# Padding columns, the order of VectorE's streams and sums, and GpSimd's row additions in a two-lane convolution scan

## The edit

The planes lose their two zero columns per image (`K` is 34, not 36), and the two outer blocks of each stream leave out the columns in which they would read zeros. Block 1, which covers every column, comes first and starts the accumulation. `last_difference` and `end_streams` of a lane, which stood between the two lanes' sums, now stand with the other streams of that lane: the difference before `last_streams`, the end streams after it. The sums of lane 0 and lane 1 follow each other, after all streams of both. GpSimd's addition for lane 0 waits for the end streams of lane 1 in the next step, that for lane 1 for lane 0's sums.

```diff
-    K = U + BLOCKS - 1
+    K = U
...
-        D = (PLANE - 1, 2 * PLANE - 1, 0, PLANE, 2 * PLANE)
+        D = (PLANE, 2 * PLANE, 1, PLANE + 1, 2 * PLANE + 1)
...
                 if step + 1 < STEPS:
-                    pool.wait_ge(ends_ready[1] if lane else middle_ready[1], step + 2)
+                    pool.wait_ge(y1_ready[0] if lane else ends_ready[1], step + 2)
...
             def blocks_of(bank, i, stream, images, first, end, onto=False):
-                for t in range(BLOCKS):
-                    last = products(by_image(bank[:, 0:S])[:, images, 0:end - first], w[:, i, t, :],
-                                    by_image(stream)[:, images, t + first:t + end],
-                                    not onto and t == 0, t == BLOCKS - 1)
+                for t in (1, 0, 2):
+                    lo, hi = max(first, 1 - t), min(end, U + 1 - t)
+                    last = products(by_image(bank[:, 0:S])[:, images, lo - first:hi - first], w[:, i, t, :],
+                                    by_image(stream)[:, images, lo + t - 1:hi + t - 1],
+                                    not onto and t == 1, t == BLOCKS - 1)
                 return last
...
                 dve.wait_ge(e2_ready[lane], step + 1)
+                if step:
+                    dve.wait_ge(ends_done[lane], step)
...
             def row_begins(lane, step):
                 input_row(lane, step)
                 first_streams(lane, step)
+                last_difference(lane, step)
                 last_streams(lane, step)
+                end_streams(lane, step)
 
             def row_ends(step):
-                outer_outputs(0, step)
-                inner_outputs(0, step)
-                last_difference(0, step)
-                last_difference(1, step)
-                end_streams(0, step)
-                end_streams(1, step)
-                outer_outputs(1, step)
-                inner_outputs(1, step)
+                for lane in LANES:
+                    outer_outputs(lane, step)
+                    inner_outputs(lane, step)
                 for c in CHAINS:
                     small_statistics(c, step)
...
             first_streams(0, LEAD)
             variance_eps(1, 0)
+            last_difference(0, LEAD)
             last_streams(0, LEAD)
+            end_streams(0, LEAD)
```

## What the kernel has to compute

```python
# x: (64, 128, 36, 100) f32; kernel: 9 taps, 128 -> 128 channels; bias: (128,)
def _L0_conv_ref(x, kernel, bias):
    w = jnp.transpose(kernel[:, :, 0, :], (2, 0, 1))
    def conv_row(row):
        return jax.lax.conv_general_dilated(row, w, window_strides=(1,), padding=[(4, 4)],
                                            dimension_numbers=('NCH', 'OIH', 'NCH'))
    def step(carry, x_row):
        inp = x_row + carry
        out = jax.nn.relu(conv_row(inp) + bias[None, :, None])
        return (out, out)
    x_rows = jnp.transpose(x, (2, 0, 1, 3))
    _, outs = jax.lax.scan(step, jnp.zeros_like(x_rows[0]), x_rows)
    return jnp.transpose(outs, (1, 2, 0, 3))

x = x + _L0_conv_ref(_gn(x), kernel, bias)     # _gn: group norm, 32 groups of 4 channels
```

## Where the time went without the edit

| | |
|---|---|
| time, median of 3 | 2064.23 us (2063.59 to 2065.5) |
| profiled execution: its time, span | 2064.77 us, 2063.0 us |
| PE (matmul) busy | 1985.0 us, 96% |
| DVE busy | 1846.3 us, 89% |
| ACT busy | 1602.9 us, 78% |
| POOL busy | 555.1 us, 27% |
| PE in the chain of work that ended last | 93% |
| mean of one weight load (PEld) | 188 to 190 ns |
| PE busy, granted clock from 400 to 800 us | 399.90 of 400.00 us, 1.00 |

### Profiler output for the unedited kernel

One profiled execution on the slowest core, in us unless ns is written; L12 is line 12 of the kernel. 1 busy time (PEld: TensorE's weight loads), 2 busy tenths in 40 slices (PEclk: granted clock), 3 DMA queues, 4 the chain that ended last, 5 costly groups with the idle time before them and its releaser, 6 DMA issues.

```text
span 2063.0 us, 28137 instructions
## 1 busy us (share of the span) xinstructions
PE 1985.0 (96%) x8806; PEld 1646.0 (80%) x8806; DVE 1846.3 (89%) x3444; ACT 1602.9 (78%) x2910; POOL 555.1 (27%) x301
## 2 busy tenths in 40 slices
PE   1599999999999999999999999999999999999998
PEld 0478888888888888888888888888888888888887
DVE  5889999999999999999999999999999999999997
ACT  6788998997888878987798889888656665666553
POOL 1022222222222222222222222222222222222222
PEclk6799999999999999999999999999999999999999
DMA  9946655566556545665565655566223423342322
GB/s 389 366 145 193 209 180 177 193 214 218 179 177 202 172 146 170 205 192 174 167 200 190 192 162 168 175 190 221 96 96 129 159 96 112 126 145 96 120 96 72
DMA packets 220627, 356.30 MB, mean 173 GB/s; under 512 B 8384, under 2 KB 203968, under 8 KB 220480
## 3 DMA queue, kind: packets, MB, share of 16 engines
q1 hardware_dynamic: 220480, 354.51, 52.4%
HBM read 236.52 MB, written 117.96 MB: 172 GB/s over the span
## 4 chain that ended last, share of the span: by engine, by line
PE 93%; DVE 2%; DMA 2%; ACT 1%; issue 1%; SPq 0%; DVEq 0%; POOLq 0%; POOL 0%; ACTq 0%
PE y_ps L421 55%; PE one_ps L421 19%; PE minus_ps L421 19%; DMA xr<-in_x 2%; DVE bn L707 1%; ACT xn L536 1%; ACT unused L584 1%; DVE z L810 0%; DVE e L820 0%; ACT unused L593 0%; DVE y_ps L796 0%; DVE part L782 0%; ACT positive L564 0%; SPq L302 0%; DVE y_ps L786 0%
## 5 line engine op out<-in xcount | busy, mean ns | idle before, releaser
L411 POOL TENSOR_TENSOR xr<-positive,xr 128x800 f32<-128x800 f32 (+1 forms) x292 | 544.9, 1866 | 1503.0 <-DVE middle L831 1095.3
L421 PE MATMUL y_ps<-ends,w 128*128 128x264 f32 (+1 forms) x3504 | 795.9, 382 | 1.9 <-DVE ends L845 1.9
L536 ACT ACTIVATE xn<-xr,norm 128x102 f32<-128x102 f32 x1520 | 776.5, 585 | 4.5 <-DVE norm L769 4.5
L421 PEld LDWEIGHTS y_ps<-ends,w 128*128 128x128 f32 x3504 | 651.7, 188 | 122.2 <-issue 2.8
L421 PE MATMUL y_ps<-e,w 128*128 128x272 f32 (+1 forms) x1752 | 446.2, 390 | 10.7 <-DVE e L820 6.3
L421 PE MATMUL one_ps<-middle,w 128*128 128x272 f32 (+1 forms) x1752 | 446.0, 390 | 6.6 <-ACT plus_one L548 6.6
L421 PE MATMUL minus_ps<-middle,w 128*128 128x272 f32 (+1 forms) x1752 | 444.3, 389 | 0.0
L421 PEld LDWEIGHTS y_ps<-e,w 128*128 128x128 f32 x1752 | 328.0, 189 | 82.4 <-DVE e L820 10.0
L561 ACT ACTIVATE positive<-y_ps 128x272 f32<-128x272 f32 (+1 forms) x292 | 155.6, 533 | 304.2 <-DVE z L810 288.6
L421 PEld LDWEIGHTS one_ps<-middle,w 128*128 128x128 f32 x1752 | 328.6, 190 | 77.4 <-issue 7.1
L810 DVE SCALAR_TENSOR_TENSOR z<-y_ps,xn 128x864 f32<-128x864 f32 (+1 forms) x284 | 296.4, 1044 | 102.4 <-PE y_ps L421 99.0
(11 more groups left out here) (65 smaller groups left out, 688.1 us busy)
## 6 DMA issues: line engine op xcount, KB each, us to landing
xr<-in_x SPq DMA_DIRECT2D x96, 1200.0 KB, 8.8
out<-xr SPq DMA_DIRECT2D x95, 1200.0 KB, 6.4
stat_in<-in_x SPq DMA_DIRECT2D x116, 900.0 KB, 5.6
xr<-in_x SPq DMA_DIRECT2D x12, 900.0 KB, 12.7
out<-xr SPq DMA_DIRECT2D x3, 400.0 KB, 3.7
xr<-in_taps SPq DMA_DIRECT2D x1, 576.0 KB, 15.1
bias_col<-in_bias SPq DMA_DIRECT2D x1, 0.5 KB, 16.6
```

The source lines that it names most:

```text
L411: nc.gpsimd.tensor_tensor(x_row(c, n, lo, hi), positive[lane][:, lo:hi, :], x_row(c, n, lo, hi), ALU.add).then_inc(row_final[lane], 1)
L421: return nc.tensor.matmul(bank, weight, moving, start=start, stop=stop, skip_group_check=True)
L536: last = nc.scalar.activation(rows_n, rows, ACT.Identity, scale=norm[c][:, g % 2, 0, b:b + 1], bias=norm[c][:, g % 2, 1, b:b + 1])
```

## On the chip

The edit saved 1.3% of the run time.

The changed kernel takes 2036.57 us (2035.26 to 2037.52, 4 runs) against 2063.91 us for the kernel before on the same chip: a ratio of 0.9866, 95% interval [0.9849, 0.9883], 27.3 us less. The prediction, 2040 us in a range of 2031 to 2060, holds. The profiled execution took 2037.52 us, its span, from the first to the last instruction, is 2035.8 us.

What follows compares the result with a forecast made beforehand. The prediction took TensorE's columns to set the pace, with a floor near 2033 us. Per step 0.215 us saved less about 0.05 given back, 0.165 x 146 = 24 us, gave 2040 us, range 2031 to 2060.

Steps and rivals of the forecast that it cites:

- The rival: Theory of the experiments: VectorE's chain, with shorter operations in a new order, sets the time; no chance given.
- The size of the saving per step: TensorE's matmuls in an ordinary step: 504 columns become 496 per image and lane, saving 0.215 us a step.
- The late middle stream: Lane 0's `middle`, behind the moved difference: ready near 3.44 us, TensorE asks at 3.40; 0.03 to 0.1 us waiting a step.
- Lane 0's sums behind all streams: Lane 0's two sums, which free `minus_ps`: done at 8.8 us, TensorE wants the bank at about 8.8; just fits.
- the strongest way to the other side: Dependences cost more: lane 0's sums 0.3 us late each step besides late `middle`, about 2075 us; slower had chance 0.11.
- a give-back of 0.05 us in every step: Deduction from each ordinary step's 0.215 us saving, with waiting for lane 0's `middle` expected at 0.03 to 0.1 us.

## Looking back

### Why the prediction was right, and where its terms were off

**The main cause: TensorE streams fewer columns.** TensorE works without a gap in an ordinary step before and after the change, at a granted clock of 1.00, so a step lasts as long as its columns take. With only the zero columns left out of the matmuls, and everything else as before, the kernel took 2038.93 us: 24.9 of the 27.3 us. The other 2.4 us are two smaller effects of opposite sign: the narrower planes gave about 7 us more (2031.78 us with fewer columns and narrower planes in the old order), and the new order took 4.8 us back. When ten more of the 496 columns per image and lane were left out of the changed kernel, a step fell from 13.377 to 13.119 us, 0.258 us where the share of the columns gives 0.270. The rival, that VectorE's chain sets the time, does not hold: nearly all of the gain is there with VectorE as before, and its new order without the column saving made the kernel slower, 2075.60 us.

**The size of the saving per step.** The prediction took 8 of 504 columns of 13.56 us, 0.215 us. Measured: 0.220 us (13.597 to 13.377). In detail it is two things. The columns alone gave 0.184 us, and the narrower planes another 0.036 us with the same columns. By the distances between starts in the traces, all of the 0.036 us lies in the eight matmuls of a step that stream 256 columns, which belong to the end products: with planes 36 wide they take 220 to 221 ns in the mean, little less than those of 264 columns (222 to 223 ns), and with planes 34 wide 216 to 217 ns. Matmuls of 264 and of 272 columns (229 ns) take the same at both widths. Why a distance of 34 instead of 36 between images speeds up just these products was not tried.

The Trainium skill states in "FP8 and Floating Point Precision", section "TensorE Precision Notes", that true f32 makes four passes through the array. At 2.4 GHz, and one column at each tick, that gives an estimate of 453 ns for a product of 272 columns; the trace before has 1.375 us from one stream to the next for three such products, 458 ns each, which agrees within about 1%. By the same rule 128 fewer columns of a step, in four passes, are an estimate of 213 ns; the measured 184 ns (columns alone) and 220 ns (with the narrower planes) lie on both sides of it.

**The late middle stream.** The prediction put the difference operation ahead of the middle stream and gave back 0.03 to 0.1 us in each step. This term was mis-sized: in the changed kernel it is zero, since an ordinary step takes 13.377 us with either order. The mechanism itself is real. With the new order alone, at planes 36 wide, TensorE's weight loads were marked 278 times as waiting for `middle`, and a step grew by 0.050 us. In the changed kernel the shorter operations make the stream ready 3.39 us behind the row's start (3.44 were foreseen), and the weight load at 3.45 us still fits beside the matmul before it.

**Lane 0's sums behind all streams.** This was foreseen as just fitting: done at 8.8 us, the bank wanted at 8.8. Measured, they are done at 8.66 us, and the weight load of the product that needs the bank starts at 8.79. The term was right, and so was the judgement that the strongest way to the other side, sums 0.3 us late, would not come.

**What the sum left out: the steps that are not ordinary.** The prediction multiplied one ordinary step by 146. By the saving of 0.220 us that would be 32 us; the profiled execution lost 27.2 us. The difference is the new order's cost where TensorE has slack to lose. The changed kernel with the old order put back took 2031.78 us, 4.8 us less. The two profiled executions lie 6.4 us apart: 4.2 us of the order's cost lie ahead of step 5 and 2.5 us between steps 5 and 140, with 0.3 us won at the end. With planes 36 wide and all columns kept, the new order cost 2.2 us ahead of step 5 (147.18 instead of 144.95 us), so the size varies.

In the start-up, the end streams of lane 0 now stand ahead of VectorE's normalisation of the second chain, and lane 1's first products could begin 0.87 us later (104.28 instead of 103.41 us). TensorE had waited 2.89 us by then instead of 0.66 us, also because its streams ahead of the wait had come back to full pace sooner (1.58 us at 98.47 us, where the old order has 2.84). The streams behind the wait took 1.96 and 2.91 us instead of 1.62 and 1.56, and the granted clock was 0.68 from 104 to 108 us. These streams passed their delay on to the second wait: ScalarE's copy of the middle products came 2.53 us later than with the old order (108.98 instead of 106.45 us), the normalisation that ScalarE does behind the copy ended later, and VectorE's next row waited for it. ScalarE and VectorE in the timeline of the changed kernel:

```profile
108.98 0.49 ACT L551 ACTIVATE plus_one<-one_ps,bias_col 128x272 f32<-128x272 f32 x1 [5.27 <-PE one_ps L423]
109.36 6.82 ACT L539 ACTIVATE xn<-xr,norm 128x102 f32<-128x102 f32 x14
...
116.22 1.01 DVE L813 SCALAR_TENSOR_TENSOR z<-y_ps,xn 128x816 f32<-128x816 f32 x1 [3.80 <-ACT xn L539]
```

TensorE waited 2.46 us there instead of 1.86 us, the next streams took 2.06 and 2.79 us instead of 1.62 and 1.56, and the granted clock was 0.63 from 118 to 122 us, where the kernel with the old order had 1.00. So parts of these stretches ran at the 1.2 GHz level, each behind a wait of TensorE; the 2.4 GHz level came back while it worked on without a gap. The slower streams make up about 3.2 of the 4.2 us. That the place of the end streams in step 2 is what begins this was argued from these rows and was not tried by itself.

Of the 2.5 us, some 1.4 come from the steps around each change to the next group of images, in which VectorE also works on the statistics (one of them takes 13.53 us where the old order has 13.30), and about 1.1 from four steps of 13.73 to 13.75 us, by the starts of `middle`, which the old order does not have (the new order alone, with planes 36 wide, has four of 13.99 to 14.01 us). One of the four, in the timeline of the changed kernel from 451 to 457 us:

```profile
452.34 1.01 DVE L813 SCALAR_TENSOR_TENSOR z<-y_ps,xn 128x816 f32<-128x816 f32 x1 [1.10 <-PE y_ps L423]
...
454.17 1.20 PEld L423 LDWEIGHTS y_ps<-e,w 128*128 128x128 f32 x6 [0.17 <-DVE e L823]
...
455.79 1.20 PEld L423 LDWEIGHTS one_ps<-middle,w 128*128 128x128 f32 x6 [0.42 <-DVE middle L834]
```

Here VectorE begins the row 0.37 us later than usual (idle 1.10 instead of 0.73), and 0.30 us of the delay reach TensorE (the `minus` products of lane 0 begin 13.68 us behind the last ones), because the new order leaves `middle` hardly any slack. What holds VectorE up in that step is open.

So it was partly luck that the total came out within 4 us of 2040: two errors nearly cancelled, a give-back of 0.05 us in every step that did not happen, 7 us, against some 5 us of start-up and irregular steps that were not priced.

### What to carry to other kernels

When one engine has no gap in its steady state, price a change by the work it takes from that engine, and check each moved result only against the moment at which that engine asks for it. Then price the start-up and the irregular steps separately: an order that is free in the steady state can still cost there. Here it had used up the slack that absorbed small delays, and in the start-up it had moved work ahead of what TensorE waited for. A part of a change that gains nothing alone should be put back alone: here the fewer columns and the narrower planes with the old order were 4.8 us faster than the whole change.

### What the runs showed of the hardware beyond that

- Some matmuls changed their pace with the distance between images in what they read and write, with the columns unchanged: those of 8 images by 32 columns took 220 to 221 ns with planes 36 wide and 216 to 217 ns with planes 34 wide, start to start; those of 8 by 33 took 222 to 223 ns at either width. The cause stays open.
- A VectorE operation that waits for the one in front begins later than an independent one. With planes 34 wide in the old order, `middle` began 0.75 us behind the operation that feeds it (1402.08 to 1402.83 us), and that one, which does not wait for its neighbour of the same size, 0.64 us behind it. In the changed kernel, with the difference in between, two operations began in 0.98 us (from 1381.14 to 1382.12 us), of which the difference by itself took 0.35. The extra operation so delayed `middle` by 0.23 us only.
